# A stencil and adapter kernel: VectorE's order repacked, a small addition moved from GpSimd to ScalarE, and a GpSimd power moved behind a product

## What was changed

On VectorE, `row_terms` runs Ym ahead of the edge reduction and the product with c_xm ahead of `finish`; V follows `finish`. On GpSimd, the addition of D*eps to the squares leaves `inverse_deviation`, and for half 2 (h = 1) the power follows Yp rather than preceding it. On ScalarE, a new function `above_zero` does the addition as a biased Identity, in three places of the batch's body and once for each pair of banks in the tail.

```diff
--- before.py
+++ after.py
@@ -368,15 +368,16 @@
                 if h == 0:
                     add_d()
                 q = pair_of(b, k, h, 4)
-                if q:
+                if q and h == 0:
                     inverse_deviation(*q)
                 lo, n = (1, H) if h == 0 else (H + 1, H - 1)
                 pool.tensor_tensor(out=Yp[:, h, :, 0:n], in0=u[:, k, :, lo:lo + n], in1=c_yp[:, :, lo:lo + n], op=ALU.mult).then_inc(s["y_done"], 1)
+                if q and h:
+
+                    inverse_deviation(*q)
 
             def inverse_deviation(q, n):
 
-                pool.wait_ge(s["squares_done"], q * 2 + 2)
-                pool.tensor_tensor(out=var_eps[:, n, :], in0=squares[:, n, :], in1=d_eps[:, :], op=ALU.add).then_inc(s["ve_done"], 1)
                 pool.wait_ge(s["ve_done"], q + 1)
                 pool.tensor_tensor(out=rstd[:, n, :], in0=var_eps[:, n, :], in1=minus_half[:, :], op=ALU.pow).then_inc(s["rstd_ready"], 1)
 
@@ -508,10 +509,18 @@
                     act.activation(spent[:, j, :], y_ps[2 * (n % 2) + j][:, :], ACT.Square, bias=neg_mean[:, n, j:j + 1],
                                    accum_out=squares[:, n, j:j + 1]).then_inc(s["squares_done"], 1)
 
+            def above_zero(q, n):
+
+                act.wait_ge(s["squares_done"], q * 2 + 2)
+                act.activation(var_eps[:, n, :], squares[:, n, :], ACT.Identity, bias=d_eps[:, 0:1]).then_inc(s["ve_done"], 1)
+
             def body(b, k):
                 last = isinstance(b, int) and b == NB - 1
                 if known(b, 2):
                     statistics((b - 2) * 2 + 1, (2 * k + 1) % 4)
+                    late = ((b - 2) * 2 + 1, (2 * k + 1) % 4)
+                else:
+                    late = None
                 if known(b):
 
                     act.wait_ge(s["h_ready"], b + 0)
@@ -522,6 +531,8 @@
                 for c in range(CB):
                     act.wait_ge(s["x_ready"], b * CB + (c + 1))
                     act.activation(xT[:, c, 1:S - 1], x_ps[(c + k) % 2][:, 1:S - 1], ACT.Relu).then_inc(s["x_taken"], 1)
+                    if c == 0 and late:
+                        above_zero(*late)
                     if c == 0:
 
                         mine = rowsT[:, :, :, b:b + 1] if isinstance(b, int) else rowsT[:, :, :, bass.ds(b, 1)]
@@ -533,9 +544,12 @@
                             centre_weights(b + 1, 1 - k, 0)
                         if known(b):
                             statistics((b - 1) * 2, (2 * (k - 1)) % 4)
+                    if c == 2 and known(b):
+                        above_zero((b - 1) * 2, (2 * (k - 1)) % 4)
                 if last:
 
                     statistics((b - 1) * 2 + 1, (2 * k + 3) % 4)
+                    above_zero((b - 1) * 2 + 1, (2 * k + 3) % 4)
                 else:
                     scale_half(b + 1, 1 - k, 1)
                     act.wait_ge(comb_in[k], batch_combs(b, k))
@@ -555,6 +569,7 @@
             all_batches(act, body)
             for q in range(2 * NB - 2, 2 * NB):
                 statistics(q, q % 4)
+                above_zero(q, q % 4)
 
         @block.tensor
         def _(pe):
@@ -924,14 +939,15 @@
                     dve.wait_ge(s["edge_done"], n - 1)
                 edge_products(h, ends)
                 dve.tensor_tensor(out=U[:, h, :, :], in0=u_ps[:, :, :], in1=c_xp[:, :, J], op=ALU.mult).then_inc(s["xp_done"], 1)
+                dve.tensor_tensor(out=Ym[:, h, :, 1:H], in0=u_ps[:, :, 0:H - 1], in1=c_ym[:, :, H * h:H * h + H - 1], op=ALU.mult).then_inc(s["ym_done"], 1)
                 dve.wait_ge(s["de_ready"], n + 1)
                 edge_columns(h)
+
+                dve.wait_ge(s["ym_done"], n + 1)
+                dve.tensor_tensor(out=u_ps[:, :, :], in0=u_ps[:, :, :], in1=c_xm[:, :, J], op=ALU.mult).then_inc(s["xm_done"], 1)
                 q = pair_of(b, k, h, 5)
                 if q:
                     finish(*q)
-                dve.tensor_tensor(out=Ym[:, h, :, 1:H], in0=u_ps[:, :, 0:H - 1], in1=c_ym[:, :, H * h:H * h + H - 1], op=ALU.mult).then_inc(s["ym_done"], 1)
-                dve.wait_ge(s["ym_done"], n + 1)
-                dve.tensor_tensor(out=u_ps[:, :, :], in0=u_ps[:, :, :], in1=c_xm[:, :, J], op=ALU.mult).then_inc(s["xm_done"], 1)
                 dve.wait_ge(s["d_done"], n + 1)
                 dve.wait_ge(s["edge_done"], n + 1)
                 dve.wait_ge(s["xm_done"], n + 1)
```

## The program it belongs to

```python
def step(f, A_grid, B_grid, dt):            # central differences inside, one-sided at the borders
    Af, Bf = A_grid[None] * f[:, None], B_grid[None] * f[:, None]
    df = -(_grad(Af[:, 0], 1) + _grad(Af[:, 1], 2))
    df += 0.5 * (_grad2(Bf[:, 0], 1) + _grad2(Bf[:, 1], 2)
                 + _grad(_grad(Bf[:, 2], 2), 1) + _grad(_grad(Bf[:, 2], 1), 2))
    return jnp.maximum(f + df * dt[:, None, None], 0.0)

def adapter(x, e):                          # x (32, 512, 512), A = 128 hidden, e the index of the expert
    h = gelu(x @ down_W.T + down_b)
    h = h @ expert_W[e].T + expert_b[e] + domain_emb[e]
    y = h @ up_W.T + up_b + x
    mu, var = mean(y), mean((y - mu) ** 2)
    return (y - mu) * rsqrt(var + 1e-5) * gamma + beta
```

## The kernel as it stood

| | before |
|---|---|
| time, median of 3 | 637.5 us (637.01 to 637.98) |
| profiled execution, its own time | 637.39 us |
| its span | 635.6 us |
| PE busy | 592.8 us (93%) |
| DVE busy | 595.4 us (94%) |
| ACT busy | 544.9 us (86%) |
| POOL busy | 562.5 us (89%) |
| granted TensorE clock, mean | 0.994 |

### Profiler output for the unedited kernel

The page is one execution under the profiler, slowest core; times in us unless marked ns, Lnnn a source line. Parts: engine busy times, 40 slices in busy tenths (PEclk is TensorE's granted clock), DMA queues, the critical chain, the costliest instruction groups (busy, mean ns, idle before and its releaser), DMA issues. The chain is left out here.

```text
span 635.6 us, 12357 instructions
## 1 busy us (share of the span) xinstructions
PE 592.8 (93%) x3667; PEld 440.2 (69%) x3667; DVE 595.4 (94%) x775; ACT 544.9 (86%) x1024; POOL 562.5 (89%) x493
## 2 busy tenths in 40 slices
PE   1897899999999999999999999999999999999994
PEld 0455777777777777777777777777777777777672
DVE  6998899999999999999999999999999999999965
ACT  0766989999999999999999999999999999999873
POOL 2288999999999999999999999999999999999951
PEclk9899999999999999999999999999999999999998
DMA  9968567766666677766666677666666777666452
GB/s 255 355 260 226 129 166 216 216 159 200 188 167 175 191 210 215 190 177 194 183 159 191 194 215 215 168 194 187 173 166 196 204 215 202 167 196 188 75 181 100
DMA packets 33911, 121.66 MB, mean 191 GB/s; under 512 B 3667, under 2 KB 5770, under 8 KB 29158
## 3 DMA queue, kind: packets, MB, share of 16 engines
q1 hardware_dynamic: 24208, 87.80, 36.9%
q0 software_dynamic: 9264, 33.05, 30.3%
q10 hardware_dynamic: 422, 0.60, 0.4%
HBM read 50.10 MB, written 38.31 MB: 139 GB/s over the span
## 5 line engine op out<-in xcount | busy, mean ns | idle before, releaser
L367 POOL TENSOR_TENSOR C<-f,W 128x1024 f32<-128x1024 f32 x63 | 159.1, 2525 | 4.1
L665 PE MATMUL x_ps<-wide,YmDYp 128*128 128x128 f32 x1008 | 143.0, 274 | 14.4 <-POOL YmDYp L374 11.2
L374 POOL TENSOR_TENSOR YmDYp<-u,c_yp 128x1020 f32<-128x1020 f32 (+1 forms) x63 | 149.5, 2374 | 0.0
L665 PEld LDWEIGHTS x_ps<-wide,YmDYp 128*128 128x128 f32 x1008 | 115.8, 140 | 38.0 <-POOL YmDYp L374 18.3
L697 PE MATMUL y_ps<-comb,hT 128*128 128x512 f32 x256 | 131.0, 593 | 0.8 <-ACT hT L551 0.8
L707 PE MATMUL x_ps<-xT,downT 128*128 128x512 f32 x256 | 115.2, 593 | 0.7 <-ACT xT L524 0.7
L699 PEld LDWEIGHTS y_ps<-wide,xbT 128*128 128x128 f32 x512 | 64.0, 140 | 67.4 <-issue 67.4
L438 ACT ACTIVATE u_ps<-f,dt_u 128x1024 f32<-128x1024 f32 x64 | 72.5, 1133 | 41.1 <-DVE V L938 38.4
L962 DVE SCALAR_TENSOR_TENSOR y_ps<-y_ps,neg_mean,gamma 128x512 f32<-128x512 f32 x128 | 90.2, 751 | 4.1 <-ACT spent L508 4.1
L978 DVE SCALAR_TENSOR_TENSOR g<-y_ps,rstd,beta 128x512 f32<-128x512 f32 x128 | 89.6, 742 | 2.1 <-POOL rstd L381 1.8
L508 ACT ACTIVATE spent<-y_ps,neg_mean 128x512 f32<-128x512 f32 x128 | 88.0, 709 | 0.0
(11 more groups left out here) (143 smaller groups left out, 1028.5 us busy)
## 6 DMA issues: line engine op xcount, KB each, us to landing
f<-in_x_dram SPq DMA_DIRECT2D x32, 1024.0 KB, 4.8
out_dram<-g SPq DMA_DIRECT2D x64, 512.0 KB, 3.1
U<-YmDYp POOLq DMA_DIRECT2D x63, 512.0 KB, 5.0
comb<-comb_dram SPq DMA_DIRECT2D x32, 258.0 KB, 4.8
comb_dram<-staged SPq DMA_DIRECT2D x1, 1032.0 KB, 4.5
c_c<-in_L_cond_B_grid_dram SPq DMA_DIRECT2D x1, 1024.0 KB, 4.9
c_xm<-in_L_cond_A_grid_dram SPq DMA_DIRECT2D x1, 1024.0 KB, 10.1
g<-in_L_cond_B_grid_dram SPq DMA_DIRECT2D x1, 1024.0 KB, 15.3
```

The lines of the kernel that those rows point to most:

```text
L367: pool.tensor_tensor(out=C[:, h, :, :], in0=f[:, k, :, J], in1=W[:, :, :], op=ALU.mult).then_inc(s["c_done"], 1)
L374: pool.tensor_tensor(out=Yp[:, h, :, 0:n], in0=u[:, k, :, lo:lo + n], in1=c_yp[:, :, lo:lo + n], op=ALU.mult).then_inc(s["y_done"], 1)
L665: return pe.matmul(bank[:, t_out * P:t_out * P + P], term, place, start=start, stop=stop, is_transpose=True, skip_group_check=True)
```

## On the chip

The kernel now needs 5.6% more time.

The kernel after takes 673.33 us, the median of four runs (670.90 to 675.98), against 637.56 us (637.01 to 637.98) for the kernel before. The ratio is 1.0562 with a 95% interval of 1.0516 to 1.0609: slower, by 35.8 us. The profiled execution took 671.88 us with a span of 670.1 us, 34.5 us above the span of before, at a mean granted clock of 0.99.

The account below looks back on a forecast made before the run. The prediction took the lengthened ring, 19.03 us, to bind instead of TensorE, by 1.08 us a batch in about 28 of 31 periods: 30 us more, with GpSimd's gain becoming slack. It forecast 667 us, between 650 and 674.

Parts of the forecast that it names:

- the ring: Up projection of half 2 through down, Gelu, u_ps, Z and normalization back: 16.63 us before, 19.03 us after, binding instead of TensorE.
- the shift of the normalization: On VectorE, the normalization moved behind Ym and the product with c_xm: it ends 2.40 us later.
- the packing: VectorE's reordering: moves the normalization back, yet was to shorten the ring a little; no size given.
- ScalarE's addition ahead of u_ps: ScalarE's new addition inside the ring: was to lengthen it a little more; no number given.
- The price of a turn: Excess of the ring over the batch period: 1.08 us a batch, in about 28 of 31 periods, 30 us.
- What GpSimd gained: GpSimd loses one small addition per half and Yp of half 2 no longer follows a power; the gain becomes slack.
- TensorE's wait of 0.35 us a batch for Yp of half 2: TensorE's one wait, for GpSimd's product: should vanish, worth 10 us alone over some 29 batches.
- the other side: ScalarE and VectorE run far enough ahead that the later normalization does not release the up projection: about 627 us; faster 0.10.

## Afterwards

### Why the kernel became slower, and what the prediction had right

**The main cause.** VectorE's normalization (the `finish` step) releases two of the four y_ps banks, and TensorE's up projection of half 2 waits for them. The change moved it behind two products of 1.2 us each, Ym and the one with c_xm, and TensorE now sits idle for it by 1.51 us a batch, 43.9 us in the whole run. A ring of dependences runs from that up projection over TensorE's down projection, ScalarE's Gelu, centre weights, statistics, xT and u_ps, to VectorE's Z (the first product of the next half 1) and the normalization, and back to the up projection of the next batch. Before, this ring took 16.69 us of a period of 17.95 us a batch; after, it takes 19.16 us and is the period. With VectorE's new order alone the kernel took 665.87 us against 637.25 us, a ratio of 1.0438; with that order alone put back in the changed kernel it took 635.89 us. The prediction gave this cause beforehand, with 667 us for the 673.33 us measured. That is close to the upper end of its range, 650 to 674 us, because a turn of the ring was priced a little too low.

**The ring, term by term.** Up projection to Gelu: 6.34 us before, 6.33 us after. Gelu to Z: 6.43 us, now 6.62 us. Z to the end of the normalization: 3.86 us, now 6.15 us. From there to the up projection: 0.06 us, taken for both. The prediction worked the ring out as 16.63 us before, without that 0.06 us, and 19.03 us after. It had the shift of the normalization at 2.40 us, where the packing left 2.29 us. It had named ScalarE's addition ahead of u_ps without a number: it took 0.18 us of the ring, from 317.20 to 317.38 us in the trace. With that addition alone moved behind u_ps the period fell to 18.98 us and the time to 666.66 us, a ratio of 1.0473 against 1.0562.

**The sum.** Forecast was 1.08 us a batch in 28 periods, 30 us. The trace shows 1.21 us (19.16 less 17.95), and about 29 periods: TensorE's 43.9 us of waiting for the normalization, divided by 1.51 us each. That is 35.1 us, beside 34.5 us between the two spans. The price of a turn was 0.13 us too small (0.18 us for the addition and 0.06 us for the hand-over, less 0.11 us of packing); the mechanism was right.

**That a ring and not the late place by itself costs the time** is shown by two cuts of about the same length. With the normalization moved up by one product of 1.2 us the kernel took 637.09 us. With the normalization left late, but ScalarE's write of u_ps moved ahead of the two xT before it (1.25 us out of the ring), it took 635.26 us. TensorE's wait for the normalization fell from 1.51 us to 0.33 us and 0.26 us.

**What GpSimd gained became slack**, as predicted. TensorE's wait of 0.35 us a batch for Yp of half 2, a product of GpSimd, vanished, and between 100 and 610 us GpSimd waits 39.5 us, in 27 batches, at its next batch's first product. What the prediction put too high is the worth of that wait where the ring has slack: 0.35 us in each of some 29 batches, 10 us, and so 627 us as the time of the other side. With VectorE's order put back, and so with the ring slack again, the wait was gone but the kernel took 635.89 us, a gain of only 0.4% (0.1% to 0.7%). Its period was 17.83 us, and in the rows read VectorE went on without a wait on another engine, so its own work left no room for the rest of the 0.35 us. TensorE also waited there 7.5 us, in 13 batches, for a transfer that GpSimd issues; what that cost was not settled.

**How the gaps were read.** The Trainium skill, Perfetto Trace Analysis, section Optimization Strategy, advises to find what a gap of the engine under study waits for, and to look into the source for the dataflow. By that, TensorE's 1.51 us lead to VectorE's normalization; a step further back, VectorE's 1.50 us lead to ScalarE's u_ps, and ScalarE's 0.83 us to TensorE, which closes the ring. The same section says that one gap repeated on the engine that should be saturated can mean too little SBUF or PSUM. The trace agrees as far as the wait is for two y_ps banks, once a batch; but reordering ScalarE alone took it from 1.51 to 0.26 us with the same banks.

### What to carry to other kernels

Before an instruction that releases a buffer is moved back in an engine's order, follow the release around to itself: add the terms over all engines, and compare the sum with the period. Slack of about 1.3 us in a ring pays for one product of 1.2 us and not for two, and a small instruction put into a ring that binds is paid in each turn, here 0.18 us. Once the ring binds, it can be cut at the engine where that is cheapest; a packing that removes small gaps from a busy engine gains nothing while it lengthens a ring by more.

### What the runs showed of the hardware

ScalarE's addition on 128x2 elements shows 0.29 to 0.36 us in its records, with a median of 0.32 us, but cost the engine 0.18 us: the next instruction started that much later, while the record of the addition still ran, and the period moved by as much. The Trainium skill, ScalarE: Activation LUTs, section Rules for kernel authors, has a budget of about 0.3 us for each activation with such a bias, and 0.83 ns an element; that agrees with the record. The 0.18 us by which the next instruction started later is less.

GpSimd's power on 128x2 elements took 0.69 to 0.72 us with the addition ahead of it on GpSimd, and 0.69 to 1.05 us in the kernel after, with the addition on ScalarE. Why some are longer was not settled.
